# A second attention pass in which VectorE's additions stand at other places of its turn

**Trace summary.** The page is one execution under the profiler, slowest core; times in us unless marked ns, Lnnn a source line. Parts: engine busy times, 40 slices in busy tenths (PEclk is TensorE's granted clock), DMA queues, the critical chain, the costliest instruction groups (busy, mean ns, idle before and its releaser), DMA issues. The chain is left out here.

```text
span 10974.1 us, 147019 instructions
## 1 busy us (share of the span) xinstructions
PE 5804.8 (53%) x30636; PEld 5149.7 (47%) x30637; DVE 7960.1 (73%) x23145; ACT 2785.9 (25%) x9334; POOL 6855.7 (62%) x6962
## 2 busy tenths in 40 slices
PE   4444444448888788887644444444435344444441
PEld 4344444447777677776643333333334333333331
DVE  3787787778888888888766666666666666666666
ACT  0344334434444444444300111111110000000000
POOL 1777777766666666666400777777760577777772
PEclk7666666667777777777765555555556555555555
DMA  4787877862222222222300222222240222222223
GB/s 114 210 234 229 238 225 232 233 192 80 78 77 78 78 78 78 78 78 77 78 12 18 53 53 53 53 53 53 53 49 21 45 53 53 53 53 53 53 53 39
DMA packets 827643, 1011.22 MB, mean 92 GB/s; under 512 B 387306, under 2 KB 654150, under 8 KB 827129
## 3 DMA queue, kind: packets, MB, share of 16 engines
q0 software_dynamic: 276992, 682.58, 25.3%
q1 hardware_dynamic: 550087, 323.95, 10.2%
q10 hardware_dynamic: 434, 3.15, 0.1%
HBM read 756.59 MB, written 252.59 MB: 92 GB/s over the span
## 5 line engine op out<-in xcount | busy, mean ns | idle before, releaser
L1421 POOL DMA_INDIRECT c_g<-ltab,c_rec x3520 | 3341.6, 949 | 1986.2 <-issue 998.1
L1454 PE MATMUL c_psA<-c_g,c_hot 128*128 128x128 f32 x7040 | 1822.3, 441 | 2673.0 <-DVE c_hot L1499 2673.0
L1454 PEld LDWEIGHTS c_psA<-c_g,c_hot 128*128 128x128 f32 x7040 | 1567.6, 328 | 2927.8 <-DVE acc L1496 2860.8
L976 POOL DMA_INDIRECT a_g<-kvtab,a_row x1760 | 1837.4, 1044 | 1163.3 <-ACT a_row L984 722.4
L525 POOL DMA_INDIRECT acc<-kvtab,ks x1664 | 1670.5, 1004 | 506.8 <-issue 499.8
L1474 DVE SCALAR_TENSOR_TENSOR c_junk<-iota,c_rec,regA 128x128 f32<-128x128 f32 x3520 | 1031.3, 349 | 1044.0 <-DMA c_g<-ltab,c_rec 1043.8
L1496 DVE TENSOR_TENSOR acc<-acc,c_psA 128x128 f32 x3520 | 995.8, 283 | 543.8 <-issue 503.9
L1499 DVE TENSOR_SCALAR c_hot<-iota,c_rec,c_gate 128x128 f32<-128x128 f32 x3520 | 1225.0, 350 | 0.0
L1429 ACT COPY c_rec<-records 128x8 f32 (+1 forms) x880 | 173.1, 197 | 3975.9 <-DVE c_hot L1499 3964.2
L597 PE MATMUL e_psT<-ident,e_rec 128*96 128x128 f32 x1664 | 383.1, 392 | 953.5 <-ACT e_rec L548 953.5
L1007 ACT ACTIVATE a_wv<-a_g,a_wv 128x64 f32<-128x64 f32 x3520 | 881.3, 332 | 0.0
(11 more groups left out here) (212 smaller groups left out, 9112.5 us busy)
## 6 DMA issues: line engine op xcount, KB each, us to landing
kvtab<-acc SPq DMA_DIRECT2D x416, 512.0 KB
c_g<-ltab,c_rec POOLq DMA_INDIRECT x3520
e_rec<-in_edge_attr SPq DMA_DIRECT2D x103, 512.0 KB
a_g<-kvtab,a_row POOLq DMA_INDIRECT x1760
acc<-kvtab,ks POOLq DMA_INDIRECT x1664
ltab<-s_trow SPq DMA_DIRECT2D x28, 451.5 KB
kvtab<-n_kv SPq DMA_DIRECT2D x14, 899.5 KB
a_cut<-breaks SPq DMA_DIRECT2D x440, 4.0 KB
```

Of the source, the lines that this page charges most:

```text
L976: nc.gpsimd.indirect_dma_start(out=g[r][:, j, :], out_offset=None, in_=kvtab2, in_offset=bass.IndirectOffsetOnAxis(row[r][:, j:j + 1].bitc ...
L1421: nc.gpsimd.indirect_dma_start(out=g[r][:, j, :], out_offset=None, in_=ltab, in_offset=bass.IndirectOffsetOnAxis(rec[r][:, j, 0:1].bitcast ...
L1454: m = nc.tensor.matmul(psA[r][:, j * D:(j + 1) * D], hot[r % 2][:, j, :], g[r][:, j, 0:D], start=True, stop=True)
```

**Timings so far.**

| what | value |
|---|---|
| time, median of 3 runs | 10973.54 us (10973.03 to 10974.89) |
| profiled execution, its own time | 10975.86 us |
| span of the profiled execution | 10974.1 us |
| busy over the span: VectorE, GpSimd, TensorE matmul, ScalarE | 73%, 62%, 53%, 25% |
| second attention pass, first to last start of its sums | 2454.5 to 5439.8 us |
| turns of the pass (forward scans) | 440 |
| turns in 1500 us of it, 3000 to 4500 us (forward scans) | 221 |
| mean of one in the pass: forward scan, backward scan | 1257 ns, 1211 ns |
| granted TensorE clock, mean of the span | 0.618 of full speed |

**Computes.**

```python
q = q_all[dst].reshape(-1, HEADS, CH)
k = k_all[src].reshape(-1, HEADS, CH)
v = v_all[src].reshape(-1, HEADS, CH)
e = (edge_attr @ We).reshape(-1, HEADS, CH)
k = k + e
alpha = jnp.sum(q * k, axis=-1) / math.sqrt(CH)
m = jax.ops.segment_max(alpha, dst, num_segments=N)
ex = jnp.exp(alpha - m[dst])
denom = jax.ops.segment_sum(ex, dst, num_segments=N)
a = ex / (denom[dst] + 1e-16)
out_e = (v + e) * a[:, :, None]
out = jax.ops.segment_sum(out_e.reshape(-1, HEADS * CH), dst, num_segments=N)
```

**Patch.** VectorE's differences move to the head of its turn. The five additions of group q-3, which stood together behind the maxima and the differences, are issued one or two at a time between products, scores, forward scan and backward scan; the fifth stands behind the maxima. The two faded additions no longer wait for one another. TensorE turns the maxima back behind the sums and no longer ahead of the scores, and three of the four matmuls that do it become transposes. The turning of the scores waits for the forward scan of the group before, no longer for its whole maxima. psA is as it was: one buffer, of which each group's sums take the place of the last one's.

```diff
--- before.py
+++ after.py
@@ -945,7 +945,7 @@
         if is_loop(value) or value > 0:
             eng.wait_ge(s, value)
 
-    def sums(j):
+    def sums(r, j):
         return psA[:, 256 * j:256 * j + (VW if j == 0 else HEADS * HW)]
 
     m_slot = psM[:, 0:4 * HEADS].rearrange("p (t h) -> p t h", h=HEADS)
@@ -991,7 +991,7 @@
 
         def alphas(q, r):
             act.wait_ge(sum_ready, q + 1)
-            nc.scalar.activation(alpha[r % 2][:], psA[:, HEADS * HW:VW], ACT.Copy, bias=1.0, scale=1.0).then_inc(alpha_ready, 1)
+            nc.scalar.activation(alpha[r % 2][:], sums(r, 0)[:, HEADS * HW:VW], ACT.Copy, bias=1.0, scale=1.0).then_inc(alpha_ready, 1)
 
         def weights(q, r):
             w = wv[r % 2]
@@ -1045,7 +1045,7 @@
 
         def turn_scores(q, r):
             pe.wait_ge(score_ready, q + 1)
-            used(pe, scanned, q)
+            used(pe, prefix_ready, q)
             for j in range(4):
                 m = nc.tensor.transpose(psS[0:HEADS, j * P:(j + 1) * P], score[r % 4][:, j, :], c["ident"][:])
             m.then_inc(score_turned, 1)
@@ -1055,8 +1055,9 @@
             pe.wait_ge(scanned, q + 1)
             used(pe, dd_ready, q)
             used(pe, ex_ready, q)
-            for j in range(4):
-                nc.tensor.matmul(m_slot[:, j, :], top_[r % 2][:, j * P:(j + 1) * P], c["ident"][0:HEADS, 0:HEADS], start=True, stop=True)
+            nc.tensor.matmul(m_slot[:, 0, :], top_[r % 2][:, 0:P], c["ident"][0:HEADS, 0:HEADS], start=True, stop=True)
+            for j in range(1, 4):
+                nc.tensor.transpose(m_slot[:, j, :], top_[r % 2][:, j * P:(j + 1) * P], c["ident"][0:HEADS, 0:HEADS])
             nc.tensor.matmul(fade_slot, fade[r % 2][:], c["ident"][0:HEADS, 0:HEADS], start=True, stop=True).then_inc(m_ready, 1)
 
         def sum_up(q, r):
@@ -1065,18 +1066,18 @@
                 pe.wait_ge(added, 5 * q + 1)
             for j in range(4):
                 n = VW if j == 0 else HEADS * HW
-                m = nc.tensor.matmul(sums(j), hot[r][:, j, :], wv[r % 2][:, j, 0:n], start=True, stop=True)
+                m = nc.tensor.matmul(sums(r, j), hot[r][:, j, :], wv[r % 2][:, j, 0:n], start=True, stop=True)
             m.then_inc(sum_ready, 1)
 
         def body(q, r, k):
             if live(q + 1):
                 query(q + 1, (r + 1) % 8)
-            if live(q - 1):
-                turn_back(q - 1, (r - 1) % 8)
             if live(q):
                 turn_scores(q, r)
             if live(q - 2):
                 sum_up(q - 2, (r - 2) % 8)
+            if live(q - 1):
+                turn_back(q - 1, (r - 1) % 8)
             if live(q + 3):
                 turn_hot(q + 3, (r + 3) % 8)
 
@@ -1094,23 +1095,28 @@
             nc.vector.tensor_tensor(hot[r][:], order[:, 1, bass.ds(4 * q, 4)].unsqueeze(2).broadcast_to([P, 4, P]),
                                     c["iota"][:].unsqueeze(1).broadcast_to([P, 4, P]), ALU.is_equal).then_inc(hot_ready, 1)
 
-        def scores(q, r, k):
+        def products(q, r, k):
             dve.wait_ge(gathered[r], 64 * k + 64)
             used(dve, score_ready, q)
             dve.wait_ge(qg_ready, q + 1)
             nc.vector.tensor_tensor(kk[:], g[r][:, :, 0:D], psQ[r % 2][:].rearrange("p (t d) -> p t d", d=D), ALU.mult).then_inc(qk_ready, 1)
+
+        def scores(q, r):
             dve.wait_ge(qk_ready, q + 1)
             nc.vector.tensor_reduce(score[r % 4][:].rearrange("p t h -> p (t h)"), kk[:].rearrange("p t (h d) -> p (t h) d", h=HEADS),
                                     AX.X, ALU.add).then_inc(score_ready, 1)
 
-        def maxima(q, r, twos):
-
+        def prefixes(q, r, twos):
 
             now, last = prefix[r % 2], prefix[(r + 1) % 2]
             dve.wait_ge(cut_in[r % 2], 16 * twos + 16)
             dve.wait_ge(score_turned, q + 1)
             used(dve, m_ready, q - 1)
             nc.vector.tensor_tensor_scan(now[:], cut[r % 2][:, 0:RUN], psS[0:HEADS, 0:RUN], last[:, RUN - 1:RUN], ALU.add, ALU.max).then_inc(prefix_ready, 1)
+
+        def maxima(q, r):
+
+            now, last = prefix[r % 2], prefix[(r + 1) % 2]
             dve.wait_ge(prefix_ready, q + 1)
             nc.vector.tensor_tensor_scan(top_[r % 2][:, RUN - 1::-1], cut[r % 2][:, RUN:0:-1], now[:, RUN - 1::-1], NEG, ALU.add, ALU.max).then_inc(top_ready, 1)
             dve.wait_ge(top_ready, q + 1)
@@ -1126,32 +1132,43 @@
                                                              min_val=0, max_val=NB - 1, skip_runtime_bounds_check_because="the table is clamped to the last bucket")
             return bs
 
-        def add(q, r, bs):
-
-            dve.wait_ge(alpha_ready, q + 1)
-            for n in range(5):
-                j = max(0, n - 1)
+        def add(q, r, bs, n):
+
+            j = max(0, n - 1)
+            if n < HEADS:
+                dve.wait_ge(added, 5 * q + 1)
+                at = acc[:, bass.ds(bs[0], 1), n * HW:(n + 1) * HW].rearrange("p o w -> p (o w)")
+                m = nc.vector.scalar_tensor_tensor(at, at, alpha[r % 2][:, n:n + 1], sums(r, 0)[:, n * HW:(n + 1) * HW], ALU.mult, ALU.add)
+            else:
                 dve.wait_ge(added, 5 * q + 1 + n)
-                if n < HEADS:
-                    at = acc[:, bass.ds(bs[0], 1), n * HW:(n + 1) * HW].rearrange("p o w -> p (o w)")
-                    m = nc.vector.scalar_tensor_tensor(at, at, alpha[r % 2][:, n:n + 1], sums(0)[:, n * HW:(n + 1) * HW], ALU.mult, ALU.add)
-                else:
-                    at = acc[:, bass.ds(bs[j], 1), :].rearrange("p o w -> p (o w)")
-                    m = nc.vector.tensor_tensor(at, at, sums(j), ALU.add)
-                m.then_inc(added, 1)
+                at = acc[:, bass.ds(bs[j], 1), :].rearrange("p o w -> p (o w)")
+                m = nc.vector.tensor_tensor(at, at, sums(r, j), ALU.add)
+            m.then_inc(added, 1)
 
         def body(q, r, k):
+            p, old = (r - 1) % 8, (r - 3) % 8
             if live(q - 3):
                 bs = buckets(q - 3)
-            if live(q):
-                scores(q, r, k)
-            if live(q - 1):
-                p = q - 1
-                maxima(p, (r - 1) % 8, p // 2 if isinstance(p, int) else 4 * k + (r - 1) // 2)
             if live(q - 2):
                 differences(q - 2, (r - 2) % 8)
+            if live(q):
+                products(q, r, k)
             if live(q - 3):
-                add(q - 3, (r - 3) % 8, bs)
+                dve.wait_ge(alpha_ready, q - 2)
+                add(q - 3, old, bs, 0)
+                add(q - 3, old, bs, 1)
+            if live(q):
+                scores(q, r)
+            if live(q - 3):
+                add(q - 3, old, bs, 2)
+            if live(q - 1):
+                prefixes(q - 1, p, (q - 1) // 2 if isinstance(q, int) else 4 * k + (r - 1) // 2)
+            if live(q - 3):
+                add(q - 3, old, bs, 3)
+            if live(q - 1):
+                maxima(q - 1, p)
+            if live(q - 3):
+                add(q - 3, old, bs, 4)
             if live(q + 3):
                 one_hot(q + 3, (r + 3) % 8)
```

**Predicted.** The prediction took a loop through VectorE, the single psA and TensorE to bound the second pass: 5.6+2.10+0.65+0.19+0.2 us, given as 8.75 us a turn; 1.96 us excess times 440 adds 860 us, giving 11,830 us (range 11,600 to 12,080).

**Effect.** Run time went up by 2.2%.

The changed kernel takes 11215.92 us (median of 4 runs, 11209.94 to 11233.77) against 10973.28 us before, measured beside it: a ratio of 1.0224, 95% interval 1.0207 to 1.0242. It is slower by 243 us, well short of the forecast 11,830 us and outside the range. The profiled execution took 11233.77 us, with a span of 11232.0 us.

A forecast was written before the change was run, and what follows sets the result against it.

The forecast's parts named there:

- the right mechanism: Second attention pass: single psA delays sums until the fifth addition; maxima turned back after them hold up VectorE's next differences.
- VectorE bounds the pass before the change: Second attention pass: VectorE busy 442 of 500 us, about 6.0 us of a 6.71 us turn.
- the loop bounds the pass after the change: VectorE's work, sums, turning back, fade and semaphores close a loop across turns of 8.75 us.
- only the one-hot matrix lay in it: Of VectorE's work, only the next one-hot (0.69 us) hides in the loop's wait.
- the fifth addition would "now" be almost the last of the turn: VectorE's turn: the fifth addition, which frees psA for the next sums, is now almost the last instruction.
- The sum of the forecast: Loop of 5.6 us VectorE, sums 2.10, turning back about 0.65, fade 0.19, semaphores about 0.2: 8.75 us a turn.
- the additions' gaps would go: VectorE: spreading removes most gaps, more than half of which stand before additions, 94.1 us over 660.
- VectorE's term: VectorE's work from differences to last addition, without the next one-hot, shrinks from 6.1 us to about 5.6.
- the price of the sums: TensorE's sums, formed after the fifth addition, take 2.10 us of each loop turn.
- Turning back and the fade: After the sums: turning back at most 1.02 us, about 0.65 with three transposes, and the fade 0.19 us.
- the 0.2 us for semaphores: Semaphore waits in the loop across the turns add about 0.2 us a turn.
- the forecast turn of 8.75 us: Second attention pass: the closed loop makes each turn 8.75 us, 1.96 us over 6.79 us, across 440 turns.

**Why the prediction missed.**

The forecast was 11,830 us, 860 us slower; the change cost 243 us. It named the right mechanism and gave it too high a price.

The main cause of the loss is a loop across the turns. The sums of a group may be formed only when all five additions of the group before are done, as there is one buffer; the fifth addition stands at the end of VectorE's turn; turning back the maxima now stands behind the sums on TensorE; and the differences, which need these maxima, now begin VectorE's next turn. VectorE waited 767.6 us there over the pass (1.74 us a turn), where it had waited 0.4 us. With a second buffer for the sums (and one in place of two for the turned one-hot matrix and the queries), the order of work on both engines kept, the wait fell to 94.8 us and the kernel took 10569.44 us, faster than the 10973.51 us before; with turning back put ahead of the sums again it took 10979.18 us. These runs show the loop. The loss is smaller than the wait because spreading the additions won about 1.15 us a turn at the same time.

- That VectorE bounds the pass before the change held: it is busy for 6.0 of 6.8 us of a turn, and the kernel with two buffers of sums, 404 us faster, has VectorE busy for 1420 of 1500 us. That the loop bounds the pass after the change held as well, and only the one-hot matrix lay in it, as forecast.
- That the fifth addition would "now" be almost the last of the turn was misread: it stood ahead of the one-hot matrix before the change too (3506.66 to 3507.82, with the one-hot from 3507.73). What closed the loop are the differences, which had come 4.6 us after the fifth addition on average and now follow it with only the one-hot matrix between, and turning back behind the sums. The sum of the forecast doesn't suffer from it.
- That the additions' gaps would go held: the idle time before the plain additions fell from 94.1 us to 2.4 us in 1500 us.
- VectorE's term, 5.6 us from differences to last addition, was too large; it measured 5.04 us on average. Only a part of the gaps was taken off. In truth nearly all of them went (0.7 of 0.8 us a turn), and the instructions also overlap more, so that the busy time of a turn shrank from 6.0 to 5.60 us: this stretch lost 1.05 of its 6.1 us, where about 0.5 us was counted. An instruction that waits for the one just before it had an idle gap ahead of it, 94.1 us for 660 plain additions, which fell to 2.4 us for 612 once other work stood between; and some instructions start before the record of the one before them has ended, as the one-hot matrix at 3512.90, ahead of the addition's end at 3512.98. The Trainium skill (VectorE: DVE Perf Modes, "The DRAIN you can't avoid") says that a next instruction waits until the pipeline is empty and that "A next op that is not held starts earlier"; the early starts agree with the second. It also says, of eight copies, that a semaphore after each cost nothing extra; here, where each addition waits for the one just before it, 0.14 us on average stood before each plain one, so a wait of this kind did cost.
- The step that failed most is the price of the sums, put at 2.10 us in every turn. It was read off one turn, in which the granted clock was at the lower level (0.51 during its sums). In the changed kernel the sums took 1.47 us on average: in 138 of 202 turns under 1.4 us, 1.18 us on average (granted clock 1.00 in one crossing of this kind), and in the other 64 2.11 us (0.50 in one crossing). The trace of before already had 65 of 220 turns with such short sums. Turning back and the fade were put at 0.84 us and took 0.83 us; the 0.2 us for semaphores was backed by no measured row, and only 0.03 us is left for it. So the whole crossing, from the end of the fifth addition to the next differences, took 2.33 us on average in place of 3.15 us, and 3.15 us only in the turns with long sums.
- The two errors, 0.56 us in VectorE's stretch and 0.82 us in the crossing, take the forecast turn of 8.75 us to the measured 7.37 us. Times 440, the difference is 607 us, about what the forecast was over.
- The clock itself became a part of the cost once TensorE stood on the path: turns of 6.99 us with short sums, 8.18 us with long ones. With four redundant matmuls added to each turn of the changed kernel, the granted clock rose from 0.79 to 0.99 in the same window and the kernel took 11030.77 us, 185 us less. The Trainium skill (TensorE: Matmul & The Clock Gate, Part 1) tells of two clock levels, of which activity releases the upper one; the trace agrees as to the levels, with 0.50 and 1.00 in two crossings, and the redundant matmuls agree as to activity.
- That only the sequence of work on TensorE might be at fault was answered by putting TensorE's part of the change alone into the kernel before: 10981.03 us, and 4.7 us of wait for the maxima in the whole pass. No run moved the differences alone.

**What to carry to other kernels.**

Spreading dependent instructions over an engine's turn pays, but between the first and the last of them the buffer that they read stays taken, here 4.3 us of a turn in place of 2.0; ask first which engine waits for the last one, and what at the head of the next turn hangs on the answer. A buffer that is released by the last of several steps closes a loop, and a second one can be worth more than the change that laid the loop bare. When TensorE moves onto the path, price its work from many turns and at both levels of the granted clock, not from one turn.

**What the runs showed of the hardware.**

- Redundant matmuls made the kernel faster: 8438 matmul records of TensorE in 1500 us against 6302 (partly since more turns fit into them) and 185 us less time, as the granted clock went from 0.78 to 0.98.
- The additions and scans of VectorE overlap where none waits for the one just before it: the same instructions, 6.3 us of records a turn in both kernels, filled 5.60 us a turn where they had filled 6.0.
- With TensorE's part of the change alone the granted clock fell to 0.64 over 3000 to 4500 us, from 0.77, though TensorE's matmuls were busy for longer (1250 against 1220 us); the cause stays open.
